# A causal-attention and FFN layer on eight cores: where the softmax epilogue of a head pair stands in the instruction order

**Trace summary.** How to read it: one execution, slowest core, us unless ns; L and a number is a source line. 1 busy time by engine, 2 the same in 40 slices (tenths; PEclk the granted TensorE clock), 3 DMA queues, 4 the chain that set the end, 5 groups by cost and what they waited for, 6 DMA issues and landing times.

```text
span 3413.6 us, 41172 instructions; the slowest of 8 cores (3394.3 to 3413.6 us)
## 1 busy us (share of the span) xinstructions
PE 2620.4 (77%) x13864; PEld 1144.9 (34%) x13864; DVE 846.0 (25%) x1496; ACT 1910.4 (56%) x2647; POOL 134.5 (4%) x221
## 2 busy tenths in 40 slices
PE   2467687696988787788788820299998999999988
PEld 0223232132222322222222200155555555555554
DVE  1565424323100322111110024311122112112211
ACT  2135575676899366777879957434444333444432
POOL 0010000000000000000000001000000000000000
PEclk9878897797999898899899965599999999999999
DMA  5433303202000110000000045400001101000000
GB/s 100 121 121 93 86 11 90 82 13 77 4 18 4 33 32 19 19 5 16 18 4 4 5 125 198 141 31 32 32 32 38 44 32 44 32 32 32 32 32 19
DMA packets 44923, 162.16 MB, mean 48 GB/s; under 512 B 5680, under 2 KB 5808, under 8 KB 40624
## 3 DMA queue, kind: packets, MB, share of 16 engines
q0 software_dynamic: 30176, 117.47, 11.7%
q1 hardware_dynamic: 14544, 42.07, 3.8%
HBM read 134.36 MB, written 33.55 MB: 49 GB/s over the span
## 4 chain that ended last, share of the span: by engine, by line
PE 50%; ACT 22%; issue 10%; DMA 10%; DVE 7%; ACTq 1%; DVEq 0%; POOL 0%; POOLq 0%; PEldq 0%; SPq 0%
ACT s_PT L514 11%; PE pSB L842 7%; PE pSA L842 7%; PE pSA L479 4%; PE pSC L868 4%; PE pSD L868 4%; PE pSB L479 3%; PE pBA L503 3%; PE pBB L503 3%; DMA s_gbuf<-w2T 2%; ACT s_PT L521 2%; DMA s_gbuf<-w1T 2%; PE pSC L412 2%; PE pBA L793 2%; DMA s_wst<-w1T 2%
## 5 line engine op out<-in xcount | busy, mean ns | idle before, releaser
L514 ACT ACTIVATE s_PT<-pBA,s_cneg 128x1024 bf16<-128x1024 f32 x512 | 583.6, 1140 | 291.2 <-PE pBA L503 290.8
L514 ACT ACTIVATE s_PT<-pBB,s_cneg 128x1024 bf16<-128x1024 f32 x448 | 511.0, 1141 | 20.3 <-PE pBB L503 19.8
L503 PE MATMUL pBA<-s_QT,s_KT 64*128 64x512 bf16 x1152 | 242.8, 412 | 246.5 <-ACT s_PT L514 228.5
L479 PE MATMUL pSA<-s_PT,s_V 128*128 128x512 bf16 x960 | 403.6, 420 | 17.7 <-DVE s_PT L531 16.0
L479 PE MATMUL pSB<-s_PT,s_V 128*128 128x512 bf16 x960 | 397.8, 414 | 0.1
L842 PE MATMUL pSA<-s_ln3T,s_w1qT 128*128 128x256 bf16 x2048 | 264.7, 272 | 2.9 <-ACT s_hT L848 2.8
L842 PE MATMUL pSB<-s_ln3T,s_w1qT 128*128 128x256 bf16 x2048 | 264.7, 272 | 0.2
L531 DVE TENSOR_TENSOR s_PT<-s_PT,s_tri 128x256 bf16<-128x256 bf16 x256 | 74.1, 292 | 750.3 <-ACT s_PT L514 638.3
L503 PE MATMUL pBB<-s_QT,s_KT 64*128 64x512 bf16 x1152 | 241.4, 411 | 24.0 <-ACT s_PT L521 5.6
L745 ACT ACTIVATE s_rstdd<-s_st2d,s_eps 128x1 f32<-128x1 f32 x96 | 27.7, 288 | 387.3 <-DVE s_st2d L743 386.9
L868 PE MATMUL pSC<-s_w2qT,s_hT 128*128 128x512 bf16 x1024 | 238.5, 393 | 6.4 <-ACT s_hT L848 6.4
(11 more groups left out here) (146 smaller groups left out, 2908.3 us busy)
## 6 DMA issues: line engine op xcount, KB each, us to landing
s_xb<-x SPq DMA_DIRECT2D x32, 512.0 KB, 4.4
s_gbuf<-w1T POOLq DMA_DIRECT2D x32, 512.0 KB, 5.5
s_gbuf<-w2T POOLq DMA_DIRECT2D x32, 512.0 KB, 4.9
s_wst<-w1T POOLq DMA_DIRECT2D x16, 1024.0 KB, 5.6
s_wst<-w2T POOLq DMA_DIRECT2D x16, 1024.0 KB, 5.6
s_xb<-x POOLq DMA_DIRECT2D x32, 512.0 KB, 3.9
y<-s_outst SPq DMA_DIRECT2D x32, 512.0 KB, 3.0
L1T<-s_ln1T POOLq DMA_DIRECT2D x8, 1024.0 KB, 5.6
```

The costliest lines, as they stand in the source:

```text
L479: par=par, c=c: e.matmul(pOT[:, 0:512], vsl, s_PT[bb][:, par * 512:(par + 1) * 512], start=(c == 0), stop=(c == nchunks - 1)),
L503: qb=qb: e.matmul(pST[:, par * 512:(par + 1) * 512], s_KT[par * 64: par * 64 + 64, pr * T + c * 128: pr * T + (c + 1) * 128], s_QT[qb][par ...
L514: S.add("ac", lambda e, pST=pST, bb=bb, pg=pg: e.activation(s_PT[bb][:], pST[:], AF.Exp, bias=s_cneg[:, 48 + pg:49 + pg], scale=0.125), re ...
```

**Starting point.**

- Time before: 3480.83 us, median of 2 runs (3421.82 and 3539.84)
- The profiled execution, its own time: 3415.74 us
- Its span, slowest core: 3413.6 us
- PE busy: 2620.4 us (77%)
- ACT busy: 1910.4 us (56%)
- DVE busy: 846.0 us (25%)
- Last epilogue of attention begins (line 542): 1984.2 us
- Mean granted TensorE clock, core 1: 0.890

**Reference program.**

```python
q, k, v = heads(layernorm(x))                 # LN(x) @ W.T + b, 16 heads
attn = einsum('bhqd,bhkd->bhqk', q, k) / sqrt(64)
attn = where(causal, attn, -inf)
attn = softmax(attn, axis=-1)
out = einsum('bhqk,bhkd->bhqd', attn, v)      # then @ Wo.T + bo
x = x + layernorm(out @ Wo.T + bo)
# h = relu(LN(x) @ q(W1).T + b1); out = h @ q(W2).T + b2; q(W): weights in {-1, 0, 1}
x = x + layernorm(ffn(layernorm(x)))
```

**Change tried.**

`pair_bundle` no longer adds the epilogue at its end but returns it as a closure, which the next call gets as `epi` and runs after the scores, the exponential and (for a chunk on the diagonal) the mask of its chunk 0. The last closure is run after the loop. The instructions of the epilogue stay the same. What remains of `fill`, and `tail`, are added before the closure of the fourth pair.

```diff
-        def pair_bundle(p, g, pr, fill):
+        def pair_bundle(p, g, pr, fill, epi=None):
...
+                if c == 0 and epi is not None:
+                    epi()
+                    epi = None
                 if len(pend) == 2:
                     emit_pv(*pend.pop(0))
                 pend.append((c, bb))
...
             for args in pend:
                 emit_pv(*args)
+            if epi is not None:
+                epi()
             sb = pr % 2
-            S.add("ac", lambda e, pg=pg: e.activation(
-                s_rrep[0:64, :], pSA[64:128, 0:512], AF.Ln,
...
+
+            def epilogue(pr=pr, g=g, pg=pg, sb=pr % 2):
+                S.add("ac", lambda e, pg=pg: e.activation(
+                    s_rrep[0:64, :], pSA[64:128, 0:512], AF.Ln,
...
+            return epilogue
...
+        carry_epi = None
         seq = [(p, g) for p in range(2) for g in range(NG)]
...
             for pr in range(4):
-                pair_bundle(p, g, pr, fill)
+                carry_epi = pair_bundle(p, g, pr, fill, carry_epi)
             for b in fill:
                 b()
...
+        if carry_epi is not None:
+            carry_epi()
+            carry_epi = None
```

More of the change, by code:

```diff
@@ L540, in pair_bundle @@
                 emit_pv(*args)
+            if epi is not None:
+                epi()
             sb = pr % 2
-            S.add("ac", lambda e, pg=pg: e.activation(
-                s_rrep[0:64, :], pSA[64:128, 0:512], AF.Ln,
[L544 to L565, removed]
+            def epilogue(pr=pr, g=g, pg=pg, sb=pr % 2):
+                S.add("ac", lambda e, pg=pg: e.activation(
+                    s_rrep[0:64, :], pSA[64:128, 0:512], AF.Ln,
+                    scale=s_cneg[64:128, 56 + pg:57 + pg]),
+                    reads=[("pSA",), ("cneg",)], writes=[("rrep",)])
+                S.add("ac", lambda e, pg=pg: e.activation(
+                    s_rrep[64:128, :], pSB[0:64, 0:512], AF.Ln,
+                    scale=s_cneg[0:64, 56 + pg:57 + pg]),
+                    reads=[("pSB",), ("cneg",)], writes=[("rrep",)])
+                S.add("ac", lambda e, pg=pg: e.activation(
+                    s_rrep[:], s_rrep[:], AF.Exp, scale=-1.0,
+                    bias=s_cneg[:, 64 + pg:65 + pg]),
+                    reads=[("rrep",), ("cneg",)], writes=[("rrep",)])
+                S.add("dv", lambda e, sb=sb: e.tensor_mul(
+                    s_OTst[sb][0:64, :], pSA[0:64, 0:512], s_rrep[0:64, :]),
+                    reads=[("pSA",), ("rrep",)], writes=[("OTst", sb, 0)])
+                S.add("dv", lambda e, sb=sb: e.tensor_mul(
+                    s_OTst[sb][64:128, :], pSB[64:128, 0:512], s_rrep[64:128, :]),
+                    reads=[("pSB",), ("rrep",)], writes=[("OTst", sb, 1)])
+                gpair = pg
+                dma("gp", d_ots[:, 4 * g:4 * g + 4, gpair, :],
+                    s_OTst[sb][:].rearrange("p (t s) -> p t s", t=4),
+                    "spill%d" % sb,
+                    reads=[("OTst", sb, 0), ("OTst", sb, 1)],
+                    writes=[("OTS", gpair, g)])
```

**Outcome.** The edit cost 2.6% of the run time.

The changed kernel takes 3505.9 us against 3416.2 us before; the ratio is 1.026, with a 95% interval from 1.0249 to 1.0272. That is 89 us more (0.026 x 3416).

The account below looks back on a forecast made before the run. ScalarE's order sets the pace at bundle boundaries, TensorE where a projection fills the gap. Terms of 23, 50 and some 5 us were summed to about +70 us on 3416, hence 3480 us, range 3415 to 3530.

Parts of the forecast that it names:

- ScalarE's start and the release of the banks: At a bundle boundary: ScalarE starts 0.47 us later; first Ln to end of second VectorE product takes 3.97 us, freeing pSB.
- Where a projection follows chunk 1: Boundaries where TensorE is the limit: pSB product +1.4 us, perhaps lower clock too; 25 at +2 us, 50 us.
- Boundaries without a projection: Bundle boundaries without fill: chunk 3's exponential moves from 1953.07 to 1953.6 or 1954.2; 38 at +0.6 us, 23 us.
- Group ends with leftover fill: The few group ends where the epilogue now overlaps leftover fill: some 5 us added.
- The strongest way to the other side: After boundaries: chunk 2's scores split TensorE's idle, full clock stays, ScalarE's 0.35 us waits vanish; 1.5 us back at 38, 3415 us.

**Why the direction was right and the size too small.**

The prediction forecast about +70 us and gave "within 2%" a chance of 0.54 and "slower by over 2%" 0.42; measured were +89 us, 2.6%.

**Cause of the outcome.** Moving chunk 0's exponential ahead of the epilogue on ScalarE lets the epilogue start later (it waits for scores that the Ln doesn't need, and then for 1 us of exponential), and everything behind the epilogue with it: the VectorE products that release pSA and pSB, and TensorE's first product, behind which chunk 3's scores stand. With Ln, Ln and Exp back at their old place, and the VectorE products and the store still deferred, the kernel took 3405.6 us (ratio to before 0.9962), 100 us less than the changed kernel; with two exponentials ahead of the epilogue instead of one, it took 3569.6 us, 64 us more than the changed kernel. A part of the loss is lower clock that follows the longer idle. With TensorE's gap filled by 8 matmuls that nobody reads in both kernels, they took 3445.5 and 3386.8 us, ratios to before of 1.0083 and 0.9898: 63 of the 89 us are left, and about 26 are gone. As the two clocks are not quite even (0.911 and 0.918 over the run, against 0.875 and 0.890 without the filling), the clock's part is at least about that.

**ScalarE's start and the release of the banks: right.** Forecast was a start 0.47 us later and a release of pSB some 3.97 us after the first Ln. In the trace ScalarE starts 0.50 us after the first scores instead of 0.02, and from the first Ln to the end of the second VectorE product it takes 3.93 us (2035.70 to 2039.63). ScalarE runs in its program's order: the Ln had its inputs about when the first scores were done and started 1.1 us behind the start of the exponential. The Trainium skill, TensorE: Matmul & The Clock Gate, section "Architectural detail: the array is 16× 32×32, not 1× 128×128", calls ScalarE and VectorE strict first-in first-out; the trace agrees.

**Where a projection follows chunk 1: right.** Forecast was +1.4 us for the delay and some lower clock, +2 us in all, 25 x 2 = 50 us. The bare delay of chunk 3's scores is 1.35 us (5.93 against 4.58 us after the first scores). A typical bundle grew by 3.03 us, 1.68 of it by a clock of 0.93 instead of 1.00, and a few early ones shrank, so that the 25 sum to +45.3 us.

**Boundaries without a projection: the size per boundary too small, the count too large.** Forecast were 38 at +0.6 us, 23 us, though the prediction had worked out both 0.5 us at full clock and 1.1 us at the lower one, and the rows that it read were at the lower one. Chunk 3's exponential came 1.21 us later there (6.92 against 5.71 us after the first scores). In the trace the 22 bundles without fill away from the first pass's end grew by 1.25 us each ((15.2 + 12.2) / 22), and 11 group starts, counted among the 38, by nothing in sum (-2.0 us). With other banks for 13 bundles, so that 25 of these boundaries no longer waited for the release, chunk 3's scores came 1.1 us earlier but the kernel took 3492.8 us, only some 13 us less: here ScalarE sets the pace, and it keeps its late start and the lower clock.

**Group ends with leftover fill: the step that failed.** The prediction gave them 5 us, from no row. The four bundles behind such ends grew by 29.5 us together. Before, the epilogue ran beside the leftover projections and was over before the next group began (4.7 and 6.2 us before its first scores, at the two where the trace was read); now it waits for these projections and then for chunk 0's scores and exponential, and ends 5.4 us after the first scores. Chunk 3's scores move from 2.8 to 2.9 us after the first ones to about 6, by 3.1 to 3.3 us and not by 1.35. And what stands behind the store in GpSimd's queue goes out late too. At one group start of the second pass, before and then after:

```profile
1197.28 0.39 PE L503 MATMUL pBA<-s_QT,s_KT 64*128 64x512 bf16 x2
...
1197.91 0.55 POOL L573 DMA_DIRECT2D s_ln1T<-L1T  x1 [5.54 <-PE pBB L503]
...
1203.37 1.89 PE L412 MATMUL pSC<-s_ln1T,s_wqT 128*128 128x512 bf16 x8 [2.41 <-DMA s_ln1T<-L1T]
```

```profile
1234.46 0.39 PE L503 MATMUL pBA<-s_QT,s_KT 64*128 64x512 bf16 x2
...
1241.16 0.55 POOL L582 DMA_DIRECT2D s_ln1T<-L1T  x1
...
1246.65 2.72 PE L412 MATMUL pSC<-s_ln1T,s_wqT 128*128 128x512 bf16 x6 [4.54 <-DMA s_ln1T<-L1T]
```

The reload of s_ln1T is issued 6.7 us after the group's first scores instead of 0.6, and TensorE waits 4.54 us for it instead of 2.41. Most of this term is not ScalarE's order: with Ln, Ln and Exp back at their old place and only the products and the store deferred, the four bundles still took 19.5 us more than before. With the whole epilogue added at once at these ends, they took 0.9 us more. The prediction had no term for the store, and yet the store sets when the next load leaves.

**The same queue gave time back elsewhere, which wasn't foreseen either.** At the end of the first pass the reload now stands ahead of the deferred store, and a wait of 10.6 us for it is gone: that bundle is 12.2 us shorter. At group starts of the first pass the 1 MB store of the normalised activations likewise leaves before the deferred store (at 520.8, some 21 us ahead of it, instead of 0.7 us behind it at 516.1). One VectorE wait for a weight load behind it fell from 7.15 to 2.50 us, and the five starts got 10.4 us shorter. With only the products and the store deferred, both gains stand as well (13.3 and 15.2 us), so they belong to that part of the change; that the 1 MB store out of the way of the weight loads is the reason at the group starts was read from the traces and not tried by itself. With the epilogue added at once where fill or tail is left, the four bundles gave back 28.5 us and the end of the pass took 13.3 us of it; that kernel stood at a ratio of 1.0241, within its interval hardly below the changed one.

**The strongest way to the other side didn't come.** It was that the clock would stay high because chunk 2's scores split the idle time, and that ScalarE's 0.35 us wait after a boundary would vanish. The mean clock in attention fell from 0.88 to 0.85, and at the boundary read that wait was 1.01 us. Splitting one idle stretch into 1.15 and 2.83 us with 0.4 us of work between didn't save the clock.

**The sum and the odds.** The prediction's three terms, 23, 50 and 5 us, add to 78 us, 2.3%; it wrote about 70 as their sum, and 3480 us is 64 over 3416. With 68 us as the bound of 2%, the nearly even chances followed from the wrong sum; its own terms spoke for "slower by over 2%". By the trace the 25 boundaries with a projection cost 45.3 us for the 50, the others outside the leftover ends 13.2 us (15.2 - 2.0) for the 23, and the leftover ends 29.5 us for the 5: 88 us. So of the 18 us between the 70 and the 88, 8 are the addition, and 10 are the leftover term, 24.5 us too small, less the 14.5 us by which the two others were too large. That these partly cancelled, the gains in the queue above all, was luck.

**What to carry to other kernels.**

Before you move an operation ahead of another on an engine that runs in program order, write down what the one that is moved back releases and who stands behind that release. Here the operation that frees an accumulator belonged as early as its inputs allowed, and an operation that had to wait for fresh work didn't belong ahead of one that was ready. Follow the stores as well: a load behind a deferred store in the same queue moves with it, for better or worse. A wait that disappears from the list at one line proves nothing until the next line in that engine's order has been looked at. And a variant whose total is back at the old time can still hold a loss and a gain that cancel: look at it by kind of place.

**What the runs showed of the hardware.**

TensorE's clock fell behind gaps of little over 2 us. In the changed kernel's bundle with a projection, TensorE idled 2.14 and 0.35 us between full stretches of work; 1.6 us after it had resumed (1340.69 against 1339.07), its products of 512 columns took 0.63 us instead of 0.38, and the bundle's mean clock was 0.93. Before, with one gap of 1.14 us, it was 1.00. Only the two levels 1.0 and 0.5 stand in the clock records of core 1, which are 2.4 and 1.2 GHz. The Trainium skill, TensorE: Matmul & The Clock Gate, section "HAM oscillation — how this bites in real kernels", tells of a matmul kernel whose clock falls anew in each wait for a load; the traces agree in kind, with waits for other engines in place of the load, and shorter ones than the 3 to 5 us of the page's loads.

Matmuls that nobody reads, put in a gap that was there anyway, paid for themselves: 34 times 8 of 512 columns made the kernel before faster, 0.9898 of its time (0.9877 to 0.9919), and 59 times 8 made the changed kernel 60 us faster.
